# Attention inside an ODE solver: the projection steps of the next head pair regrouped, and P.V moved at block changes

**Profiler page.** One profiled execution on the slowest core, in us unless ns is written; L12 is line 12 of the kernel. 1 busy time (PEld: TensorE's weight loads), 2 busy tenths in 40 slices (PEclk: granted clock), 3 DMA queues, 4 the chain that ended last, 5 costly groups with the idle time before them and its releaser, 6 DMA issues.

```text
span 9134.6 us, 159717 instructions; the slowest of 8 cores (9104.2 to 9134.6 us)
## 1 busy us (share of the span) xinstructions
PE 6225.5 (68%) x65784; PEld 3355.3 (37%) x65784; DVE 3927.0 (43%) x6265; ACT 5383.7 (59%) x4658; POOL 752.2 (8%) x650
## 2 busy tenths in 40 slices
PE   3319739893787488658855884688478748864886
PEld 2214414441443244324423442344244424432443
DVE  5553553234433633353345335433543353335334
ACT  6642232222787278638854883588268727863884
POOL 0000010001000300130021001000300040012000
PEclk9999969997999799879988997899799979987998
DMA  8651032212001110120021011001100121012004
GB/s 265 231 188 60 8 111 90 79 70 72 22 22 31 58 26 22 55 74 22 22 76 54 25 27 56 29 22 27 65 27 22 31 95 26 22 52 77 22 19 151
DMA packets 257085, 560.16 MB, mean 61 GB/s; under 512 B 87408, under 2 KB 87920, under 8 KB 256368
## 3 DMA queue, kind: packets, MB, share of 16 engines
q1 hardware_dynamic: 256368, 549.93, 18.9%
HBM read 363.20 MB, written 136.31 MB: 55 GB/s over the span
## 4 chain that ended last, share of the span: by engine, by line
PE 54%; DVE 17%; ACT 14%; issue 9%; DMA 5%; SPq 1%; DVEq 1%; POOL 0%; ACTq 0%; POOLq 0%
ACT o_pp L1551 11%; PE o_pV L1463 10%; PE o_pJ L1379 10%; PE o_pA L1440 6%; PE o_pA L1512 6%; PE f_pS L1026 5%; PE o_pJ L1385 4%; PE o_pB L1440 3%; PE f_pS L1045 2%; DVE o_uu L1848 2%; PE o_pB L1361 2%; DVE o_ks L1653 2%; ACT o_yq L1531 2%; DVE o_uu L1850 2%; DVE o_vv L1643 1%
## 5 line engine op out<-in xcount | busy, mean ns | idle before, releaser
L1551 ACT ACTIVATE o_pp<-o_pA,o_negc 128x2048 bf16<-128x2048 f32 (+1 forms) x1408 | 2688.3, 1909 | 716.1 <-PE o_pA L1444 714.7
L1463 PE MATMUL o_pV<-o_vv,o_pp 128*128 128x65 bf16 x32768 | 1512.5, 195 | 123.8 <-DVE o_hy L1712 118.0
L1551 ACT ACTIVATE o_pp<-o_pB,o_negc 128x1024 bf16<-128x1024 f32 x1400 | 1573.2, 1124 | 7.8 <-PE o_pB L1444 3.5
L1463 PEld LDWEIGHTS o_pV<-o_vv,o_pp 128*128 128x128 bf16 x32768 | 1188.8, 98 | 989.0 <-issue 964.5
L1379 PE MATMUL o_pJ<-o_hqT,o_wq 128*128 128x512 bf16 x3840 | 1122.0, 383 | 234.9 <-DVE o_ks L1653 136.2
L1566 ACT ACTIVATE o_hy<-o_uu 128x1024 bf16<-128x1024 f32 x128 | 135.2, 1056 | 1309.0 <-DVE o_uu L1850 1309.0
L1361 PE MATMUL o_pB<-id,o_yq 128*128 128x128 f16 x2048 | 209.8, 267 | 910.4 <-ACT o_yq L1531 897.1
L1385 PE MATMUL o_pJ<-o_wq,o_hqT 128*128 128x128 bf16 x7680 | 568.9, 219 | 201.3 <-DVE o_vv L1643 142.2
L1512 PE MATMUL o_pA<-o_wo,o_yqT 128*128 128x512 bf16 x2048 | 631.0, 477 | 28.7 <-DVE o_yqT L1630 28.7
L1711 DVE RECIPROCAL o_rden<-o_pV 128x4 f32<-128x4 f32 x512 | 92.9, 182 | 1077.1 <-PE o_pV L1463 1077.1
L1385 PEld LDWEIGHTS o_pJ<-o_wq,o_hqT 128*128 128x128 bf16 x7680 | 441.8, 98 | 277.7 <-issue 275.8
(11 more groups left out here) (229 smaller groups left out, 9364.9 us busy)
## 6 DMA issues: line engine op xcount, KB each, us to landing
o_zt<-z_h SPq DMA_DIRECT2D x112, 512.0 KB, 3.8
f_w<-wT SPq DMA_DIRECT2D x48, 1024.0 KB, 7.6
o_wq<-wT SPq DMA_DIRECT2D x192, 256.0 KB, 3.2
acc_h<-o_ac SPq DMA_DIRECT2D x96, 512.0 KB, 2.6
o_ac<-acc_h SPq DMA_DIRECT2D x96, 512.0 KB, 4.9
wT<-p_stg SPq DMA_DIRECT2D x168, 256.0 KB, 2.1
o_qx<-o_qs SPq DMA_DIRECT2D x128, 256.0 KB, 3.9
p_w<-wgate SPq DMA_DIRECT2D x32, 512.0 KB, 11.0
```

Of the source, the lines that this page charges most:

```text
L1463: ins = te.matmul(self.pV[:, t * 66:t * 66 + 65], self.pp[u % 4][:, j * 512 + t * 128:j * 512 + (t + 1) * 128], self.vv[b][:, kt, h01 * 66 ...
L1551: ins = se.activation(out=self.pp[u % 4][:, 0:k * 512], in_=self.scores(u)[:, 0:k * 512], func=ACT.Exp, scale=0.125, bias=self.negc[b][:, ...
```

**Old kernel.**

| Group of instructions | count | busy us | mean ns |
|---|---|---|---|
| L1551 exp, 4 tiles (pA) | 1408 | 2688.3 | 1909 |
| L1551 exp, 2 tiles (pB) | 1400 | 1573.2 | 1124 |
| L1463 P.V matmul | 32768 | 1512.5 | 195 |
| L1379 q and k projection matmul (one per step) | 3840 | 1122.0 | 383 |
| L1385 v projection matmul (four per step) | 7680 | 568.9 | 219 |

**Task.**

```python
def ode_func(z, Wqkv, Wo_o, a_o, b_o):
    B, N, D = z.shape                      # 16 heads of 64
    h = dyn_tanh(z, a_o, b_o)
    qkv = bit_linear(h, Wqkv).reshape(B, N, 3, H_ODE, hd)
    q, k, v = (qkv[:, :, 0], qkv[:, :, 1], qkv[:, :, 2])
    attn = jax.nn.softmax(jnp.einsum('bnhd,bmhd->bhnm', q, k) * scale, axis=-1)
    out = jnp.einsum('bhnm,bmhd->bnhd', attn, v).reshape(B, N, D)
    return bit_linear(out, Wo_o)

def ode_block(x, Wqkv, Wo_o, a_o, b_o):
    dt = 1.0 / ODE_STEPS                   # ODE_STEPS = 2
    z = x
    for _ in range(ODE_STEPS):
        k1 = ode_func(z, Wqkv, Wo_o, a_o, b_o)
        k2 = ode_func(z + k1 * (dt / 2), Wqkv, Wo_o, a_o, b_o)
        k3 = ode_func(z + k2 * (dt / 2), Wqkv, Wo_o, a_o, b_o)
        k4 = ode_func(z + k3 * dt, Wqkv, Wo_o, a_o, b_o)
        z = z + (k1 + 2 * k2 + 2 * k3 + k4) * (dt / 6.0)
    return z
```

**Change tried.**

`steps(u)` now gives each group of 8 steps to three units in a row, as 3, 3 and 2, and no unit holds steps of two groups; some units between get none, and the last four units of a head pair have none. `pe_av` takes a range of tiles and no longer calls `pe_steps`. The loop of `pe_a` treats three cases: in a unit that holds the end of one block and the start of the next, the old block's P.V comes first, then the scores of u+2, then the steps, then the new block's P.V; in a unit that starts a block, scores, steps, P.V; in all others scores, P.V, steps. The wait for the weights is made in a head pair's first group only.

```diff
@@ pe_proj
-            te.wait_ge(self.wl[b], 48 * (L // 2 + 1))
+            if g == 0:
+                te.wait_ge(self.wl[b], 48 * (L // 2 + 1))
@@
-    def pe_av(self, te, st, u):
+    def pe_av(self, te, st, u, lo, hi):
         h, p0, k = self.units[u]
         hp, h01 = divmod(h, 2)
         L, b = st * HP + hp, (st * HP + hp) % 2
-        if u == self.first[h] and h01 == 0:
-            te.wait_ge(self.pjf, 13 * L + 12)
-        for j in range(k):
+        for j in range(lo, hi):
             ncc, kt = divmod(p0 + j, 16)
             m = st * 64 + 4 * h + ncc
-            if kt == 0:
-                self.pe_steps(te, st, u)
-                if m >= 1:
-                    te.wait_ge(self.yn_s, m)
+            if kt == 0 and m >= 1:
+                te.wait_ge(self.yn_s, m)
...
-        if p0 % 16 != 0 and p0 // 16 == (p0 + k - 1) // 16:
-            self.pe_steps(te, st, u)
 
     def steps(self, u):
         hp = self.units[u][0] // 2
-        lo, hi = self.first[2 * hp], self.first[2 * hp + 2]
-        done = lambda n: sum(4 if v % 2 else 1 for v in range(lo, min(n, hi - 5)))
-        total = done(hi)
-        return range(96 * done(u) // total, 96 * done(u + 1) // total)
+        i = u - self.first[2 * hp]
+        n = self.first[2 * hp + 2] - self.first[2 * hp] - 4
+        for g in range(12):
+            r = i - g * n // 12
+            if 0 <= r < 3:
+                return range(8 * g + (0, 3, 6)[r], 8 * g + (3, 6, 8)[r])
+        return range(0)
@@ pe_a
         for u in range(self.nU):
-            hp = self.units[u][0] // 2
+            h, p0, k = self.units[u]
+            hp = h // 2
+
+            cut = 16 - p0 % 16 if p0 % 16 else 0
+            if u == self.first[2 * hp]:
+                te.wait_ge(self.pjf, 13 * (st * HP + hp) + 12)
+            if 0 < cut < k:
+                te.wait_ge(self.p_rdy, st * self.nU + u + 1)
+                self.pe_av(te, st, u, 0, cut)
             if u + 2 < self.nU:
                 self.pe_s(te, st, u + 2)
             else:
                 te.wait_ge(self.p_rdy, st * self.nU + u + 1)
-            self.pe_av(te, st, u)
+            if cut < k:
+                self.pe_steps(te, st, u)
+                self.pe_av(te, st, u, cut, k)
+            else:
+                self.pe_av(te, st, u, 0, k)
+                self.pe_steps(te, st, u)
```

More of the change, by code:

```diff
@@ L1465, in pe_av @@
                                 self.vv[b][:, kt, h01 * 66:h01 * 66 + 65],
-                                start=(kt == 0 and t == 0),
-                                stop=(kt == 15 and t == 3))
+                                start=(kt == 0 and t == 0), stop=(kt == 15 and t == 3))
             if kt == 15:
                 ins.then_inc(self.av)
-        if p0 % 16 != 0 and p0 // 16 == (p0 + k - 1) // 16:
-            self.pe_steps(te, st, u)
     def steps(self, u):
         hp = self.units[u][0] // 2
-        lo, hi = self.first[2 * hp], self.first[2 * hp + 2]
-        done = lambda n: sum(4 if v % 2 else 1 for v in range(lo, min(n, hi - 5)))
-        total = done(hi)
-        return range(96 * done(u) // total, 96 * done(u + 1) // total)
+        i = u - self.first[2 * hp]
[5 more added lines that the diff above has]
+        return range(0)
     def pe_steps(self, te, st, u):
```

**Effect.** The kernel now needs 5.0% less time.

The kernel with the change took 8687.86 us, median of 4 runs (8679.12 to 8699.63), against 9146.67 us for the kernel before on the same chip (9131.36 to 9147.79, 4 runs). The ratio is 0.9504, with an interval from 0.9492 to 0.9515: faster by 4.96%, 459 us.

A forecast was written before the change was run, and what follows sets the result against it. TensorE and ScalarE nearly even, held back by TensorE's bank waits; 77.2 to 70.6 us per head pair, 6.6 us times 56, about 370 us, plus some 15 us, gives 8765 us, range 8630 to 8920.

The forecast's parts named there:

- What bounds the stage: Attention stages: TensorE 66.37 and ScalarE 66.06 us busy of 77.2; neither full, TensorE's mid-unit stops make scores late.
- most of these waits leave the path: Projection bank waits (377 us) and P.V's waits at block changes (118.0 us): most of these 495 us would go.
- the floor of a head pair: Head pair with projections: cannot fall below about 66.4 us, 10.8 us less than 77.2.
- uneven pairs of units: Light pairs and last four units without steps: TensorE waits for ScalarE, an estimated 6 times 0.5 us per head pair.
- late evictions: VectorE's other work still delays some emptying of the bank, an estimated 1.2 us per head pair.
- The way to end slower: Up to three steps in large units delay small scores: 0.5 us, 22 pairs, 56 times, 616 us; about 9270 us.
- The hope for the last head pairs: Last head pairs, having only the block changes and no projections, would give some 15 us more.

The follow-up runs named there:

- new steps alone: The kernel before with only the new `steps(u)`, old order at block changes and in a unit kept: 8760.73 us, ratio 0.9596.
- new order alone: The kernel after with the old `steps(u)`; changed order and one weights wait per head pair stay: 8978.06 us, ratio 0.9834.

**Why the prediction was right, and which term was too small.**

**The cause.** The kernel became 459 us faster (ratio 0.9504, 0.9492 to 0.9515), mainly because TensorE no longer waits in mid-unit for VectorE to empty the projections' only PSUM bank. These waits fell from 436 to 114 us, those of P.V at block changes from 118 to 26 us. With nothing but the steps moved by one, so that every group change fell inside a unit again, the kernel took 9207 us, 79 us more than the kernel before on that chip. The new steps alone brought 368 us; the new order, together with waiting for the weights once per head pair instead of once per group, brought 150 us. Of the 150, about 92 us are the shorter waits of P.V; most of the rest comes from a handover of the bank, from TensorE to VectorE and back, that is 0.11 us shorter each time (0.94 rather than 1.05 us in a like group change), most likely because the weights' wait is gone from it. The two parts overlap: they add up to 518 us, and together they bring 459. The traces fit that: with the new steps only 249 of 520 waits for the bank are left to be shortened, and P.V's wait falls to 79 us with the new steps alone already.

**What bounds the stage** was right. The prediction read TensorE and ScalarE as nearly even, with TensorE's stops as what kept ScalarE from its scores. ScalarE's wait for `pA` fell from 715 to 267 us, 448 us, nearly as much as the time.

**That most of these waits leave the path** was right: 414 of 554 us went. The prediction counted 495 us, because it left out one wait for the bank, that of a v group for the eviction of k (59.1 us). The rest of the sum did not depend on that.

**The term that was mis-sized** is the floor of a head pair. The prediction took 77.2 us for one, allowed a fall to 66.4 us, TensorE's busy time there, and put 4.2 us of remaining waits on top (3.0 us for uneven pairs of units, 1.2 us for late evictions): 6.6 us less per head pair. The window was a few units too long (869 matmuls, where a head pair has 836), and the granted clock fell in it; between two copies of `negc`, at full clock, a head pair took 72.48 us, with TensorE busy for 62.02. With these numbers the same sum gives 66.2 us, 6.3 us less, so the window did little harm. Measured at full clock it fell by 7.68 us, to 64.80 us. The remaining waits were estimated well: 64.80 us is 3.9 us above TensorE's busy time after the change. It was the floor that did not hold: TensorE's own busy time, taken as fixed, fell too, from 62.02 to 60.87 us in a head pair with the same 836 matmuls.

The difference of 1.08 us between 7.68 and 6.6, times 56, is 60 of the 77 us by which the predicted 8765 us was too high. Head pairs that were not at full clock gave 29 us more than that, which the prediction did not have, and the last head pairs of the stages 13 us less than it hoped.

**The way to end slower**, that up to three steps in a large unit would hold up the next small scores, did not come about. Giving the small units more of the steps (4, 1, 3 or 2, 4, 2 in a group's three units) gave a ratio of 0.9527 (0.9511 to 0.9543), no better than the even 3, 3, 2.

**The hope for the last head pairs**, which have no projections, did not come true: 15 us in all had been forecast. From the last `negc` of a stage to the end of its last exponential it was 501.0 us before and 499.4 us after, added up over the eight stages, 1.6 us less. There ScalarE is busy nearly all the time (62.17 us in the first stage's last head pair before, which took 62.87), so shorter waits of TensorE had nothing to give.

**Left open.** The wait for weights, now made once per head pair, was not run by itself; the 0.11 us per handover is read from like group changes in the traces. The change of time exceeds the sum of the two waits by 45 us with the whole change. The shorter busy time of the projections and the head pairs with a lower granted clock before are of that size and more, but no run isolates either.

**What to carry to other kernels.**

Where several accumulation groups share one bank, look at what stands between the last matmul of one and the first of the next: independent work as long as the eviction hides it, while two groups back to back pay for all of it. The Trainium skill, in Perfetto Trace Analysis, section Optimizing Tensor Performance, advises to rotate independent matmul groups through different banks; no run here gives these groups a second bank. Where one bank has to serve them all, as `pJ` does here, spacing them in time removed most of the wait: 436 us became 114 us. When the gain of such a move is sized, add up the waits by name, and check the sum against the idle time of the engine that they starve: here 414 and 448 us, beside 459 us measured.

**What the runs showed that was not expected.**

A stop costs TensorE more than its idle time. In the head pairs at full clock a run of one projection step (steps that TensorE does in a row, with nothing between them) shows 0.38 us, of two 0.59, of three 0.81 or 0.82 and of four 1.03 us, about 0.17 us plus 0.21 us per step; ends of matmuls are modelled in the profile. A wait that cuts a run in two therefore adds an estimated 0.17 us of busy time, worked out from these durations. The whole execution bears this out. Counted from `steps(u)`, with a cut at every group change inside a unit, the kernels make these runs of steps, and the projections (L1379 and L1385 before) keep TensorE busy for:

| kernel | runs of steps | busy us, q and k + v |
|---|---|---|
| before | 2520 | 1122.0 + 568.9 = 1690.9 |
| with the change | 2016 | 1060.4 + 541.7 = 1602.1 |
| new steps alone | 2016 | 1059.7 + 541.1 = 1600.8 |
| steps weighted towards small units | 2016 | 1059.0 + 541.7 = 1600.7 |
| group changes back in a unit | 2632 | 1132.3 + 569.4 = 1701.7 |

504 fewer runs go with 88.8 us less, 0.18 us each, and 616 more with 99.6 us more, 0.16 us each. (The new order alone is left out, as its trace lacks records.) Whether the array itself works that much less is not shown, as the ends are modelled.

The granted clock is a second thing. With every group change inside a unit, a head pair's window reads:

```profile
4318.21:4392.63 74.42, 62.06 (x836) 33.14 (x834) 26.57 (x52) 63.12 (x45) 0.00 (x0) 1.00 0.09 23
```

It takes 74.42 us at a granted clock of 1.00 throughout: in this window the stops did not lower the clock, and the time went to the waits themselves. In the kernel before it was not always so. Of its 48 head pairs that are not the first of a stage, 13 had a mean granted clock of 0.98 and took 73.9 to 74.4 us, where one at full clock takes 72.48; after the change none of the 48 was below 1.00, and with every group change inside a unit none either. The head pair that the prediction showed is one of the 13. Right behind its stop of 1.06 us the granted clock stood at 0.50, the lower of its two levels (1.2 GHz), until about 4321:

```profile
4318.00:4319.00 1.00, 1.00 (x4) 0.13 (x4) 0.21 (x1) 0.00 (x0) 0.00 (x0) 0.50 0.00 0
```

So the 2.70 us that ScalarE then waited for scores hold the lower clock too. Behind a like stop of 1.05 us at full clock it waited 1.85 us:

```profile
4246.31 1.97 ACT L1551 ACTIVATE o_pp<-o_pA,o_negc 128x2048 bf16<-128x2048 f32 x1 [1.85 <-PE o_pA L1444]
```

Why the clock fell in these 13 head pairs, and in none of the 48 of the kernel with the most stops, is not shown.
